# Biases of five node projections: from products of ones on TensorE to additions on VectorE

## What was changed

The five bias rows are laid out on all partitions instead of one, and the products of ones leave `nodes` in these places. VectorE empties the banks of fx, k, v and q, with an addition of the bias in place of ScalarE's copy. For the slice output, the typed layer and the skip projection VectorE adds the bias to X ahead of the products' results. The bias of the slice logits (`b_slice`) remains a product of ones.

```diff
-            nodes(pe, "fx", XNT, A3.w("W_fx", k=2), 512, A3.padded("b_fx"))
+            nodes(pe, "fx", XNT, A3.w("W_fx", k=2), 512)
...
-            nodes(pe, "l3_out", oxT, A3.w("W_out", k=4), C, A3.padded("b_out"))
+            nodes(pe, "l3_out", oxT, A3.w("W_out", k=4), C)
...
-            for w in range(W):
-                wait_full(act, "fx", w)
-                out_by(act.activation(fx[:, w, :, 0:128], bank("fx", w)[0:P, :].rearrange("p (q c) -> p q c", q=4), ACT.Copy), "act")
...
             ins.then_inc(sem("matrix_ready"), 1)
+            link(dve.tensor_tensor(X[:, :, :], X[:, :, :], A3.w("b_out")[0:P, :].unsqueeze(1).broadcast_to((P, W, C)), ALU.add))
+            for w in range(W):
+                wait_full(dve, "fx", w)
+                out_by(dve.tensor_tensor(fx[:, w, :, 0:128], bank("fx", w)[0:P, :].rearrange("p (q c) -> p q c", q=4),
+                                         A3.w("b_fx")[0:P, :].rearrange("p (q c) -> p q c", q=4), ALU.add), "dve")
...
-                nodes(pe, f"g2_{t}", h1T, w2[:, t], C, G2.padded("b2")[:, t * C:(t + 1) * C])
+                nodes(pe, f"g2_{t}", h1T, w2[:, t], C)
...
+            wait_blob(dve, 4)
+            for t in range(2):
+                for w in range(W):
+                    ins = dve.scalar_tensor_tensor(X[:, w, :], G2.w("b2")[0:P, t * C:(t + 1) * C], nmask[:, t, w:w + 1], X[:, w, :],
+                                                   ALU.mult, ALU.add)
+                link(ins)
...
-                nodes(pe, "l3_" + s, XNT, G3.w("W" + s, k=2), C, G3.padded("b" + s))
+                nodes(pe, "l3_" + s, XNT, G3.w("W" + s, k=2), C)
...
-            for k, s in enumerate("kv"):
-                for w in range(W):
-                    wait_full(act, "l3_" + s, w)
-                    out_by(act.activation(kvb[:, w, k * C:(k + 1) * C], bank("l3_" + s, w)[0:P, 0:C], ACT.Copy), "act")
-            for w in range(W):
-                wait_full(act, "l3_q", w)
-                out_by(act.activation(qn[:, w * C:(w + 1) * C], bank("l3_q", w)[0:P, 0:C], ACT.Copy), "act")
...
+            wait_blob(dve, 6)
+            for k, s in enumerate("kv"):
+                for w in range(W):
+                    wait_full(dve, "l3_" + s, w)
+                    out_by(dve.tensor_tensor(kvb[:, w, k * C:(k + 1) * C], bank("l3_" + s, w)[0:P, 0:C], G3.w("b" + s)[0:P, :], ALU.add), "dve")
+            for w in range(W):
+                wait_full(dve, "l3_q", w)
+                out_by(dve.tensor_tensor(qn[:, w * C:(w + 1) * C], bank("l3_q", w)[0:P, 0:C], G3.w("bq")[0:P, :], ALU.add), "dve")
+            link(dve.tensor_tensor(X[:, :, :], X[:, :, :], G3.w("bskip")[0:P, :].unsqueeze(1).broadcast_to((P, W, C)), ALU.add))
             add_to_x(dve, "l3_skip")
```

More of the change, by code:

```diff
@@ L133, in blobs @@
     b[2] = [("WT", stack(w.transpose(0, 2, 1))), ("attn", attn_blocks()), ("Wn", stack(w))]
-    b[3] = [("W_fx", rowsplit(i["L1_ffn_W_fx"])), ("b_fx", row(i["L1_ffn_b_fx"])),
+    b[3] = [("W_fx", rowsplit(i["L1_ffn_W_fx"])), ("b_fx", per_row(i["L1_ffn_b_fx"])),
             ("W_x", rowsplit(i["L1_ffn_W_x"])), ("b_x", col(i["L1_ffn_b_x"])),
@@ L137, in blobs @@
             ("W_q", twice(i["L1_ffn_W_q"])), ("W_k", twice(i["L1_ffn_W_k"])), ("W_v", twice(i["L1_ffn_W_v"])),
-            ("W_out", rowsplit(i["L1_ffn_W_out"])), ("b_out", row(i["L1_ffn_b_out"])),
+            ("W_out", rowsplit(i["L1_ffn_W_out"])), ("b_out", per_row(i["L1_ffn_b_out"])),
             ("temp", per_row(i["L1_ffn_temperature"])), ("nodes16", node_numbers())]
     b[4] = [("W0", stack(i["L2_gnn_W0"])), ("W1", stack(i["L2_gnn_W1"])), ("W2", stack(i["L2_gnn_W2"])),
-            ("b0", col(i["L2_gnn_b0"])), ("b1", col(i["L2_gnn_b1"])), ("b2", row(i["L2_gnn_b2"]))]
+            ("b0", col(i["L2_gnn_b0"])), ("b1", col(i["L2_gnn_b1"])), ("b2", per_row(i["L2_gnn_b2"]))]
     b[5] = [("W1", rowsplit(i["L2_ffn_W1"])), ("b1", col(i["L2_ffn_b1"])), ("Wg", rowsplit(i["L2_ffn_Wg"])),
@@ L144, in blobs @@
     b[6] = [(n, rowsplit(i["L3_gnn_" + n])) for n in ("Wq", "Wk", "Wv", "Wskip", "We")]
-    b[6] += [(n, row(i["L3_gnn_" + n])) for n in ("bq", "bk", "bv", "bskip")]
+    b[6] += [(n, per_row(i["L3_gnn_" + n])) for n in ("bq", "bk", "bv", "bskip")]
     b[6] += [("Wt", col(i["L3_gnn_Wt"])), ("bt", col(i["L3_gnn_bt"]))]
@@ L324, in build @@
                 plan("xmT", 8, "act")
-                plan("fx", W, "act")
+                plan("fx", W, "dve")
                 plan("slice", W, "dve")
@@ L349, in build @@
                 for s in ("k", "v", "q"):
-                    plan("l3_" + s, W, "act")
+                    plan("l3_" + s, W, "dve")
                 plan("l3_skip", W, "dve")
```

## The program it belongs to

```python
# layer 3
fx = x @ W_fx + b_fx                     # 256 -> 512
...
out = out_x @ W_out + b_out              # 512 -> 256
# layer 4, for each of two node types t, kept for the nodes of that type
y_t = relu(relu([agg, x] @ W0[t] + b0[t]) @ W1[t] + b1[t]) @ W2[t] + b2[t]
# layer 6
q = (x @ Wq + bq).reshape(n, HEADS, C)
k = (x @ Wk + bk).reshape(n, HEADS, C)
v = (x @ Wv + bv).reshape(n, HEADS, C)
...
out = out + (x @ Wskip + bskip)
```

## Where the time went without the edit

| | |
|---|---|
| time, median of 3 | 2199.77 us (2188.25 to 2200.7) |
| profiled execution: time, span | 2194.76 us, 2193.0 us |
| TensorE products, busy | 1750.8 us (80%) |
| VectorE, busy | 1187.1 us (54%) |
| ScalarE, busy | 560.5 us (26%) |
| chain that ended last, by engine | PE 57%, issue 14%, DVE 11%, POOL 9% |
| mean granted clock of TensorE | 0.861 |

### Its profile

How to read it: one execution, slowest core, us unless ns; L and a number is a source line. 1 busy time by engine, 2 the same in 40 slices (tenths; PEclk the granted TensorE clock), 3 DMA queues, 4 the chain that set the end, 5 groups by cost and what they waited for, 6 DMA issues and landing times.

```text
span 2193.0 us, 35581 instructions
## 1 busy us (share of the span) xinstructions
PE 1750.8 (80%) x7078; PEld 1191.1 (54%) x7079; DVE 1187.1 (54%) x3956; ACT 560.5 (26%) x1943; POOL 618.2 (28%) x659
## 2 busy tenths in 40 slices
PE   3677777777879987777748687999999999967779
PEld 3323333333557864444424365768887777643357
DVE  8785555555222215555578763011543888776653
ACT  4002222222333332222322232121532111110021
POOL 0017777777100025555300000000002555520000
PEclk7559999999979885555569988998999999989989
DMA  4016666666510145555426422110644778971300
GB/s 178 0 30 171 171 169 171 169 170 170 161 77 1 49 142 171 155 153 154 123 59 179 135 101 110 68 63 1 219 141 134 239 242 276 302 222 79 115 1 12
DMA packets 174436, 289.82 MB, mean 132 GB/s; under 512 B 24788, under 2 KB 138087, under 8 KB 171561
## 3 DMA queue, kind: packets, MB, share of 16 engines
q1 hardware_dynamic: 135494, 166.19, 22.9%
q0 software_dynamic: 38880, 122.88, 20.1%
HBM read 229.14 MB, written 59.83 MB: 132 GB/s over the span
## 4 chain that ended last, share of the span: by engine, by line
PE 57%; issue 14%; DVE 11%; POOL 9%; DMA 4%; ACT 3%; DVEq 1%; SPq 0%; POOLq 0%; ACTq 0%
PE PSUM L775 15%; PE PSUM L753 11%; POOL arena_gnn L896 5%; PE PSUM L1421 5%; PE PSUM L849 4%; POOL arena_gnn L907 4%; PE PSUM L1976 4%; PE PSUM L1428 3%; PE PSUM L1978 3%; PE PSUM L1977 3%; DMA arena_gnn<-xn_tab,arena_gnn 3%; DVE arena_gnn L1565 2%; PE PSUM L1971 1%; DVE arena_gnn L2074 1%; PE PSUM L723 1%
## 5 line engine op out<-in xcount | busy, mean ns | idle before, releaser
L804 POOL DMA_INDIRECT arena_gnn<-kv_tab,idx_src x162 | 153.1, 945 | 714.7 <-DMA kv_tab<-arena_gnn 596.4
L804 POOL DMA_INDIRECT arena_gnn<-h_tab,idx_hs x162 | 153.9, 950 | 362.2 <-DMA h_tab<-arena_gnn 246.0
L849 PE MATMUL PSUM<-arena_gnn,oh 128*125 128x264 f32 (+1 forms) x648 | 193.2, 434 | 56.5 <-DVE arena_gnn L2074 29.8
L775 PE MATMUL PSUM<-arena_ffn 128*125 128x256 f32 (+1 forms) x1080 | 234.9, 376 | 1.1 <-ACT arena_ffn L762 1.1
L775 PEld LDWEIGHTS PSUM<-arena_ffn 128*125 128x125 f32 x1080 | 202.2, 194 | 31.7 <-ACT arena_ffn L762 2.1
L896 POOL DMA_INDIRECT arena_gnn<-in_blob_dram,idx_src x162 | 153.8, 950 | 197.0 <-DVE typ L615 146.6
L931 PE MATMUL PSUM<-arena_gnn 128*128 128x256 f32 x324 | 113.5, 432 | 111.4 <-ACT arena_gnn L966 111.1
L849 PEld LDWEIGHTS PSUM<-arena_gnn,oh 128*125 128x125 f32 x648 | 96.8, 189 | 152.8 <-issue 152.8
L907 POOL DMA_INDIRECT arena_gnn<-xn_tab,arena_gnn x162 | 153.3, 946 | 49.4 <-issue 49.4
L849 PE MATMUL PSUM<-arena_gnn 128*125 128x512 f32 x324 | 166.0, 594 | 0.0
L1421 PE MATMUL PSUM<-arena_gnn,arena_ffn 125*128 x324 | 110.5, 445 | 67.0 <-issue 64.4
(11 more groups left out here) (357 smaller groups left out, 3400.1 us busy)
## 6 DMA issues: line engine op xcount, KB each, us to landing
he_tab<-arena_gnn SPq DMA_DIRECT2D x162, 128.0 KB, 1.9
arena_gnn<-he_tab SPq DMA_DIRECT2D x162, 128.0 KB, 2.1
arena_ffn<-in_blob_dram SPq DMA_DIRECT2D x10, 2048.0 KB, 11.7
msg_tab<-arena_ffn SPq DMA_DIRECT2D x162, 64.0 KB, 1.6
arena_gnn<-since_tab SPq DMA_DIRECT2D x27, 384.0 KB, 4.1
enc_tab<-arena_gnn SPq DMA_DIRECT2D x27, 384.0 KB, 2.8
arena_gnn<-msg_tab SPq DMA_DIRECT2D x81, 128.0 KB
arena_gnn<-enc_tab SPq DMA_DIRECT2D x81, 128.0 KB
```

Source lines behind the costliest of these rows:

```text
L775: ins = pe.matmul(bank(stage, v)[0:P, 0:n], a[:, k, P * v:P * v + P], w[:, k, :], start=k == 0, stop=k == K - 1 and bias is None)
L804: pool.indirect_dma_start(buf[:, b, :], None, table, bass.IndirectOffsetOnAxis(ap=idx[:, t:t + 1], axis=0)).then_inc(sem(f"gathered{b}"), 16)
L849: pe.matmul(PSUM[0:P, ds(w, n)], onehot, part, start=False, stop=False).then_inc(sem(loop + "_product"), 1)
```

## Measured

Change in run time: -1.0%.

The changed kernel takes 2172.78 us (median of 6, 2169.46 to 2174.82) beside 2196.1 us for the kernel before (median of 6). The ratio is 0.9898 with a 95% interval of 0.9875 to 0.9921: about 22 us less, between 17 and 27. The profiled execution took 2171.79 us, with a span of 2170.0 us.

What follows compares the result with a forecast made beforehand. TensorE was taken to bound the program wherever the change acts, with VectorE waiting for it. From 2199.8 us, and 2194.8 profiled, taking off 5 x 0.86 + 35 x 0.43 = 19.4 us gave 2179 us, range 2169 to 2190.

Steps and rivals of the forecast that it cites:

- the 40 products of ones: Bias products in slice projection (5), slice output (5), typed layer (10) and last layer (20): 19.4 us, all on TensorE's chain.
- 5 x 0.86 + 35 x 0.43: Five 512-wide pairs in the slice projection at 0.86 us, 35 256-wide pairs elsewhere at 0.43 us, together 19.4 us.
- the additions on VectorE are free: Added VectorE work in slice projection, typed and last layers hides in its waits; nothing given back beyond a microsecond or two.
- 14.08 us of idle time: VectorE's idle time before the first slice product, said to fit one 2.1 us add and five evictions of about 0.7 us.
- The addition over X: In the slice projection, one VectorE add estimated at 2.1 us, five times the 0.42 us of a 256-wide add.
- The ten typed additions: Typed layer: ten VectorE adds, about 5 us, falling where VectorE waits for the hidden products.
- The last layer's clock: Clock in the stretch around the last layer's gathers, read as 0.99, so little was said to be hidden there.
- gathers would still come in time: Last layer: gathers began 8.8 us ahead of the first key; the lead shrinks by 4.3 us and should still do.
- the microsecond or two that was allowed for: Most that was expected to be given back, by gathers or features that land late.
- The rival: Half-speed clock through last layer's and slice projections: about 17 + 9 us more, about 2205 us; slower by over 1%: 0.03.
- the two likelier chances: Whole program's time: within 1% of before, 0.59; faster by over 1%, 0.38.

## Review

### Why the prediction was right

The prediction was 2179 us, in a range of 2169 to 2190; the time is 2172.78 us. It reasoned that the 40 products of ones stand on TensorE's chain at 19.4 us, and that what VectorE takes over is hidden. Both steps held; some sizes were off, and part of the difference of 6.2 us stays open.

**What the removed products were worth: right.** It counted 5 x 0.86 + 35 x 0.43 = 19.4 us, all on the chain. The main cause of the gain is that these 40 products of ones are no longer there. With products of zeros and the bias rows put back in their place, and everything else as changed, the time was that of before, ratio 1.0 (0.9984 to 1.0015), against 0.9898 without them. In the traces, the slice projection lost 4.30 us (12.88 to 8.58), the slice output 2.15 (11.05 to 8.90), and the typed layer's product stretch 4.3 (93.2 to 88.9). The last layer lost 8.6 us (27.2 to 18.5) between two kernels whose layer ahead, the gated experts, took the same 186.9 us: the one with all products put back, and the one with only q, k, v and skip changed. That is 19.4 us.

The Trainium skill, in "TensorE: Matmul & The Clock Gate", section "Step-by-step: what each phase is for", says that a product's time goes by the columns that stream through, one per cycle. The trace agrees on the columns: a product of 256 columns took 0.43 us, the one of ones with its one useful row as much as a real one, and a product of 512 columns took 0.86 us. One column per cycle at 2.4 GHz would be an estimate of 0.11 us for 256; these 32-bit products took four times that, and the measured time decides.

**That the additions on VectorE are free: right.** It argued that VectorE had 14.08 us of idle time after its matrix work, waited through the typed layer's hidden products, and needs 0.42 us for a group that comes every 0.86 us. After the change VectorE still waits for TensorE after every eviction (about 1.0 us in the slice projection, 0.44 us in the last layer). With the seven biases left out, and ScalarE copying, the time was 2176.06 us, ratio 0.9912 (0.9883 to 0.9941), not faster than with the additions. For q, k, v and skip TensorE's groups took 18.96 us there with ScalarE's copies, and 18.53 us with VectorE's additions when only these four were changed; the layer ahead took 187 us in both.

**Sizes that were off, without weight.** The addition over X was put at 2.1 us, five times a 256-wide one, and took 1.48 us as one wide instruction. The Trainium skill, "VectorE: DVE Perf Modes", section "The TRN2 errata — SBUF-src ops pay a fixed extra latency per instruction", has (N + 151) cycles at 0.96 GHz for a 32-bit addition of two tensors, so that one wide instruction pays the fixed part once. That is an estimate of 1.49 us for 1,280 elements and 0.42 us for 256; the trace has 1.48 us, and 0.42 us for the 256-wide one, which reads one operand from PSUM. The ten typed additions were put at 5 us and took 4.17 us.

The last layer's clock was read as 0.99, but from a window that opens 4.5 us after its groups begin. The first two of the 20 bias pairs stood on the chain at 0.85 and 0.76 us and not at 0.43, with a granted clock of 0.56 over the stage's first 7 us. In the profiled pair the 20 groups lost 9.05 us (28.71 to 19.66) where 8.6 were counted.

**That gathers would still come in time: right for the first; a small give-back later is open.** The first gather began 8.8 us ahead of the first key before, and begins 5.0 us ahead now (1652.97 and 1658.01 us); the lead shrank by 3.8 us where 4.3 was said. The addition of the first key still waits for TensorE's product and not for the gather. From the score loop to the end the changed kernel took 513.57 us, and the one before 512.81 us; over five traces this stretch ran from 512.8 to 516.5 us, so a give-back of the microsecond or two that was allowed for is neither shown nor excluded.

**That the clock could cost more: it did not.** The rival was a clock that stays low once TensorE's stream is thinner, for some 2205 us. In the last layer's projections TensorE lost 2.5 us to the lower clock after the change (19.66 against 20 x 0.86 us), and 2.8 us before (28.7 against 20 x 1.295 us). The five slice projection groups took 8.58 us, five times the 1.72 us that their real products took before, so nothing was lost to the clock there.

**The 3 to 4 us beyond 19.4 stay open.** The 2179 us were counted from 2198.4, between the first three runs before (2199.8) and the profiled one (2194.8). Six runs before have a median of 2196.1 us, and that is 2.3 us of the difference; the other 3.9 us are gain beyond the count. Of the 23.0 us between the two profiled spans, 19.3 lie in the three changed stages (6.4, 4.1 and 8.8) and 3.7 in code that is the same in both: 3.2 us less up to the slice attention, 1.3 less in the expert layer, 0.8 more at the end. Over five traces the first of these stretches ran from 1257.3 to 1263.7 us, the second from 182.3 to 187.2, with no order by what the kernel does. The interval of 17 to 27 us holds 19.4. Whether the change moves those stretches, or they came out short by luck, no run shows. Luck also decided between the two likelier chances, within 1% (0.59) and faster by over 1% (0.38): the ratio of 0.9898 lies on that line, and its interval on both sides.

### What to carry to other kernels

A bias added by a product of ones costs a whole product, here 0.43 us for 256 columns and 0.86 us for 512. If TensorE paces the stage, and the engine that empties the bank waits for it at every group, move the bias into the eviction. Look at that engine's wait at each group, not at its busy share of the program: here VectorE waited 0.87 us at each group of the skip projection, though it was busy for 54% of the program. And count the records on the chain: 40 pairs at their recorded lengths gave 19.4 us of a gain of 22 (17 to 27).

### What the runs showed of the hardware that was not expected

**The recorded clock of an early stretch can differ twofold without any difference in time.** Windows from 50 to 100 us, in code that is the same in both kernels (busy us of PE, PEld, DVE, ACT, POOL, then granted clock, DMA share, GB/s). Before:

```profile
50.00:100.00 50.00, 32.62 (x178) 23.08 (x177) 34.46 (x109) 0.00 (x0) 0.00 (x0) 0.50 0.00 0
```

and after:

```profile
50.00:100.00 50.00, 32.65 (x178) 23.06 (x177) 34.48 (x110) 0.00 (x0) 0.00 (x0) 1.00 0.00 0
```

The stretch is recorded at 1.2 GHz before and at 2.4 GHz after, and TensorE is busy for 32.6 us in both. The 80 products of L661, at its start, have a median of 421 ns in either trace:

```profile
L661 PE MATMUL PSUM<-arena_gnn x80: 421/421/472, 49.7 to 66.6; 128*128 128x80 f32 x80
```

```profile
L661 PE MATMUL PSUM<-arena_gnn x80: 421/421/473, 49.6 to 66.5; 128*128 128x80 f32 x80
```

(the first line is of before, the second of after). The weight loads of these products tell which record to believe (after):

```profile
L661 PEld LDWEIGHTS PSUM<-arena_gnn x80: 288/333/338, 49.5 to 66.3; 128*128 128x128 f32 x80
```

They have a median of 333 ns in all five traces. Loads of the same shape in the slice stage's first products (L753, before) took 0.33 to 0.34 us each where the granted clock was 0.50 (1264.8 to 1268.4 us), and have a median of 190 ns over all 32. So the durations fit 1.2 GHz in either trace, and the record of 2.4 GHz is the one that misleads there. The step in the program's mean clock, 0.861 to 0.892, is therefore no gain. It comes and goes within one kernel: of 19 runs of the kernel before, nine show 0.858 to 0.861 and ten 0.888 to 0.894, at mean times of 2196.6 and 2195.2 us; with all products put back it is four and six, both at a mean of 2195.1 us. The Trainium skill, "TensorE: Matmul & The Clock Gate", section "Seeing it yourself", warns that the clock's records were seen to be unreliable on trn2; here the records differed and the durations did not.

**A stage's length scatters with the clock at its start, so compare stages only at equal clocks.** The windows over the whole of the last layer's projections, in the kernel with all products back:

```profile
1646.68:1678.14 31.46, 29.63 (x132) 24.70 (x133) 11.88 (x28) 2.05 (x6) 5.83 (x6) 0.95 0.35 108
```

and in the kernel before:

```profile
1646.97:1680.19 33.22, 31.24 (x132) 25.83 (x133) 3.90 (x12) 7.87 (x21) 5.67 (x6) 0.90 0.34 97
```

The same products took 1.8 us less at a mean clock of 0.95 than at 0.90; over the first 7 us of the stage the clock was 0.76 and 0.56. Across all five traces the executions with the long gated-expert layer ahead (186.9 to 187.2 us) had the short last stage, by 1.3 to 1.8 us. What sets this phase was not tried.
